# Rounding the queries on ScalarE instead of GpSimd in a fused attention and expert kernel

**Profiler page.** The page is one execution under the profiler, slowest core; times in us unless marked ns, Lnnn a source line. Parts: engine busy times, 40 slices in busy tenths (PEclk is TensorE's granted clock), DMA queues, the critical chain, the costliest instruction groups (busy, mean ns, idle before and its releaser), DMA issues.

```text
span 656.7 us, 13818 instructions
## 1 busy us (share of the span) xinstructions
PE 600.8 (91%) x3787; PEld 520.1 (79%) x3788; DVE 453.4 (69%) x1432; ACT 400.2 (61%) x1095; POOL 413.8 (63%) x503
## 2 busy tenths in 40 slices
PE   8899899999989999998999999999998999999940
PEld 6688788778768877876787787788797999999940
DVE  5768676876867687686768768787578555655626
ACT  3777676677577667756766775767544444444420
POOL 4998964696478469647846974775555644435430
PEclk9999999999999999999999999999999999999985
DMA  9221400000000000000000000001013222222229
GB/s 271 77 68 45 121 1 1 10 26 1 2 22 13 0 9 25 0 2 22 13 0 9 25 0 1 21 24 24 28 55 102 74 60 62 59 60 60 66 90 321
DMA packets 34856, 30.74 MB, mean 47 GB/s; under 512 B 4880, under 2 KB 31216, under 8 KB 34800
## 3 DMA queue, kind: packets, MB, share of 16 engines
q1 hardware_dynamic: 30160, 20.51, 11.2%
q0 software_dynamic: 4352, 8.99, 4.1%
q10 hardware_dynamic: 288, 0.66, 0.3%
HBM read 17.93 MB, written 12.21 MB: 46 GB/s over the span
## 4 chain that ended last, share of the span: by engine, by line
PE 50%; POOL 21%; DVE 12%; issue 10%; DMA 3%; ACT 3%; POOLq 0%; SPq 0%; DVEq 0%; ACTq 0%
POOL xs_dram L407 9%; PE bank L524 8%; PE bank L528 7%; PE bank L525 7%; PE bank L632 6%; PE bank L827 6%; POOL pr L429 5%; PE bank L653 3%; PE bank L816 3%; POOL qT L422 2%; POOL qT L420 2%; PE bank L657 2%; DVE pr L1110 1%; DVE qT_in L1098 1%; PE bank L649 1%
## 5 line engine op out<-in xcount | busy, mean ns | idle before, releaser
L912 ACT ACTIVATE pr<-pr,nmax 128x128 f32<-128x128 f32 (+3 forms) x256 | 141.8, 555 | 100.9 <-DVE nmax L1110 100.3
L429 POOL TENSOR_TENSOR pr<-pr,rinv 128x128 f32<-128x128 f32 (+2 forms) x192 | 115.4, 631 | 44.6 <-DVE rinv L1117 44.1
L499 POOL DMA_INDIRECT y_dram<-pr,wgu_in x72 | 69.1, 960 | 76.4 <-ACT pr L1005 71.4
L1110 DVE CUSTOM_DVE_ANT_0 pr<-bank,cst 128x128 f32<-128x128 f32 (+3 forms) x256 | 114.0, 487 | 4.1 <-PE bank L528 1.0
L632 PEld LDWEIGHTS bank<-cst,pr 128*128 128x128 f32 x640 | 75.5, 141 | 41.6 <-POOL pr L429 12.7
L632 PE MATMUL bank<-cst,pr 128*128 128x128 f32 x640 | 91.7, 275 | 10.3 <-POOL pr L429 7.7
L1098 DVE SCALAR_TENSOR_TENSOR qT_in<-bank,bq_sb,pe_sb 128x512 f32<-128x512 f32 x64 | 47.9, 749 | 61.5 <-PE bank L528 54.7
L422 POOL TENSOR_TENSOR qT<-qT_in,qT 128x512 fp32r<-128x512 f32 x64 | 82.1, 1283 | 5.2
L420 POOL CAST qT<-qT_in 128x512 fp32r<-128x512 f32 x64 | 39.8, 621 | 71.1 <-DVE qT_in L1098 70.2
L407 POOL DMA_INDIRECT xs_dram<-payload,slot x64 | 63.8, 997 | 17.7 <-issue 15.0
L1005 ACT ACTIVATE pr<-bank,wgu_in 128x128 f32<-128x128 f32 x72 | 26.5, 368 | 77.2 <-PE bank L827 77.2
(11 more groups left out here) (177 smaller groups left out, 1488.8 us busy)
## 6 DMA issues: line engine op xcount, KB each, us to landing
wgu_in<-xs_dram SPq DMA_DIRECT2D x72, 65.0 KB, 1.9
x_all<-L_attn_x SPq DMA_DIRECT2D x8, 256.0 KB, 5.4
out<-x_all SPq DMA_DIRECT2D x8, 256.0 KB, 6.0
wgu_in<-L_ffn_Wg SPq DMA_DIRECT2D x9, 176.0 KB, 2.3
wgu_in<-L_ffn_Wu SPq DMA_DIRECT2D x9, 176.0 KB, 2.6
wd_sb<-L_ffn_Wd SPq DMA_DIRECT2D x2, 576.0 KB, 6.3
y_dram<-pr,wgu_in POOLq DMA_INDIRECT x72
xs_dram<-payload,slot POOLq DMA_INDIRECT x64, 2.3
```

Of the source, the lines that this page charges most:

```text
L429: pool.tensor_tensor(p, p, rinv[:, h % 2, qt:qt + 1].broadcast_to((128, (qt + 1) * 128)), ALU.mult).then_inc(pool_pn, 1)
L499: pool.indirect_dma_start(y_dram[:, :], bass.IndirectOffsetOnAxis(ap=xs[:, i, D:D + 1].bitcast(I32), axis=0), ys[:, i, :], None).then_inc( ...
L912: act.activation(p, p, ACT.Exp, bias=nmax[:, h % 2, qt:qt + 1], scale=-1.0, accum_out=rsum[:, h % 2, qt:qt + 1]).then_inc(act_p, 1)
L1110: dve.tensor_tensor_reduce(out=pr[:, h % 2, PR[qt]:PR[qt + 1]], in0=s_bank[qt], in1=cst[:, C_MASK + T - w:C_MASK + T], scale=-SCALE, scala ...
```

**Old kernel.**

| | before |
|---|---|
| time, median of 3 runs | 658.05 us (657.57 to 658.83) |
| the profiled execution, its own time | 658.56 us |
| its span in the trace | 656.7 us |
| TensorE (PE) busy | 600.8 us, 91% |
| VectorE (DVE) busy | 453.4 us, 69% |
| GpSimd (POOL) busy | 413.8 us, 63% |
| ScalarE (ACT) busy | 400.2 us, 61% |
| shares of the chain that ended last | PE 50%, POOL 21%, DVE 12%, issue 10%, DMA 3%, ACT 3% |

**Reference program.**

```python
q = (x @ Wq + bq).reshape(Bsz, Tlen, NUM_HEADS, HEAD_DIM)
kv = x @ Wkv + bkv
k, v = (kv[..., :HEAD_DIM], kv[..., HEAD_DIM:])
...
q = q + pe[None, None, :, :]
k = k + pe[None, :, :]
scores = jnp.einsum('bhqd,bkd->bhqk', q, k) * scale
scores = jnp.where(causal[None, None, :, :], scores, jnp.finfo(scores.dtype).min)
probs = jax.nn.softmax(scores, axis=-1)
attn = jnp.einsum('bhqk,bkd->bhqd', probs, v)
...
gate = jax.nn.silu(jnp.einsum('th,ehi->tei', xf, Wg))
hidden = gate * jnp.einsum('th,ehi->tei', xf, Wu)
out = jnp.einsum('tei,eih,te->th', hidden, Wd, cw)
```

**Patch.** ScalarE makes the rounded part of the next head's queries, between its second and third exponential of the step. In an element's last step it makes that of the next element's head 0 instead, after it has rounded the next element's keys. GpSimd waits for ScalarE's semaphore instead of VectorE's and does only the subtraction.

```diff
--- before.py
+++ after.py
@@ -274,7 +274,7 @@
         pad_ready = sem("pad_ready"); pad_out = sem("pad_out"); pad_zero = sem("pad_zero")
         dve_step = sem("dve_step")
         act_whi = sem("act_whi"); dve_wlo = sem("dve_wlo"); ld_gu = [sem("ld_gu0"), sem("ld_gu1")]
-        pool_gu = sem("pool_gu"); pool_qh = sem("pool_qh"); pool_ql = sem("pool_ql"); act_kh = sem("act_kh")
+        pool_gu = sem("pool_gu"); act_qh = sem("act_qh"); pool_ql = sem("pool_ql"); act_kh = sem("act_kh")
         dve_kl = sem("dve_kl"); pool_step = sem("pool_step"); dve_xl = sem("dve_xl"); m_xTl = sem("m_xTl")
         dve_xn = sem("dve_xn"); dve_kT = sem("dve_kT"); dve_vw = sem("dve_vw"); dve_q = sem("dve_q")
         dve_negs = sem("dve_negs"); pool_pn = sem("pool_pn"); act_pn = sem("act_pn"); dve_ri = sem("dve_ri"); dve_pTl = sem("dve_pTl")
@@ -413,12 +413,8 @@
                 pool.wait_ge(xs_out, (b + 1) * (16 * SCATTERS))
                 pool.sem_inc(rows_free, 1)
 
-            def query_parts(b, h):
-                pool.wait_ge(dve_q, 8 * b + h + 1)
-                if not isinstance(b, int):
-                    passed(pool)
-                pool.tensor_copy(qT[0][:, h % 2, :], qT_in[:, h % 2, :]).then_inc(pool_qh, 1)
-                pool.wait_ge(pool_qh, 8 * b + h + 1)
+            def query_rest(b, h):
+                pool.wait_ge(act_qh, 8 * b + h + 1)
                 pool.tensor_tensor(qT[1][:, h % 2, :], qT_in[:, h % 2, :], qT[0][:, h % 2, :].bitcast(F32),
                                    ALU.subtract).then_inc(pool_ql, 1)
 
@@ -441,9 +437,9 @@
                 early = isinstance(b, int) and b < 2
                 for s in range(H):
                     if s < H - 1:
-                        query_parts(b, s + 1)
+                        query_rest(b, s + 1)
                     elif not last:
-                        query_parts(b + 1, 0)
+                        query_rest(b + 1, 0)
                     if not early and s < 3:
                         dispatch(b - 2, 3 * s, 3 * s + 2)
                     if early and b == 0 and s > 0:
@@ -469,7 +465,7 @@
             pool.memset(sparerows, 0.0).then_inc(pad_zero, 1)
             pool.wait_ge(pad_zero, 2)
             rstds(0, 0)
-            query_parts(0, 0)
+            query_rest(0, 0)
 
             pool.wait_ge(ld_o, LD_O)
             n, halves = H * D // 2, wo_in
@@ -913,6 +909,10 @@
                                bias=nmax[:, h % 2, qt:qt + 1], scale=-1.0,
                                accum_out=rsum[:, h % 2, qt:qt + 1]).then_inc(act_p, 1)
 
+            def queries(b, h):
+                act.wait_ge(dve_q, 8 * b + h + 1)
+                act.copy(qT[0][:, h % 2, :], qT_in[:, h % 2, :]).then_inc(act_qh, 1)
+
             def normalise(b, h):
                 act.wait_ge(dve_ri, 8 * b + h + 1)
                 p = pr[:, h % 2, PR[QT - 1]:PR[QT]]
@@ -948,6 +948,8 @@
                         project_x(b + 1)
                     exps(b, s, 0)
                     exps(b, s, 1)
+                    if s < H - 1:
+                        queries(b, s + 1)
                     exps(b, s, 2)
                     if s in (0, 1, 3, 4, 5):
                         values(b, {0: 0, 1: 2, 3: 4, 4: 6, 5: 7}[s])
@@ -957,6 +959,7 @@
                         evacuate(*one, 1)
                     if s == H - 1 and not last:
                         project_k(b + 1, 1 - odd)
+                        queries(b + 1, 0)
                     if has_one:
                         evacuate(*one, 2)
                     normalise(b, s)
@@ -976,6 +979,7 @@
             act.wait_ge(pe_wvT, 1)
             act.copy(wvT, o_bank[:, 0:D]).then_inc(act_wvT, 1)
             project_k(0, 0)
+            queries(0, 0)
             value_weights(0)
             value_weights(1)
             body(0, True, False, 0)
```

**Effect.** The edit cost 1.2% of the run time.

The changed kernel takes 666.50 us (median of 4 runs, 665.60 to 667.12) where the kernel before takes 658.44 us (median of 4, one run more than in the table above): a ratio of 1.0125, 95% interval 1.0105 to 1.0144. It is slower, and above the range of the prediction. The profiled execution of the change has a span of 663.8 us, 7.1 us longer than before.

What follows compares the result with a forecast made beforehand. TensorE sets the attention pace. Six elements add 1.2 to 4.2 us, element 0 gains 1.3 and loses 0.6, element 1 loses 1.2: +1.7 to +4.7, taken as +2.5, so 660.5 us (655.5 to 664.5).

Steps and rivals of the forecast that it cites:

- relief: Heads 1 and 2: GpSimd gains 0.7 us twice per element; TensorE wins back only waits of 0.3 to 0.4 us.
- step 6: Head 6: a loss of 0.6 us in element 0, where exponentials are the chain; no loss counted for later elements.
- step 0: Head 0: GpSimd 1.0 to 1.4 us late, value eviction 0.6 us late, TensorE loses about 0.7 us.
- element 0: First element: gains about 1.3 us at its start, where GpSimd is the chain, loses 0.6 us in head 6.
- first steps of elements 2 to 7: Heads 0 to 2 of six elements: net +0.2 to +0.7 us each, together +1.2 to +4.2 us.
- element 1: Second element: a loss of about 1.2 us, counted apart from the six elements.

**Why the prediction was wrong.**

The prediction was 660.5 us (655.5 to 664.5), slower with a chance of 0.60. The direction was right; the time was 666.5 us, 8.1 us above the kernel before where 2.5 us were forecast.

**The main cause.** The measured loss is the sum of two delays of TensorE less a relief. With the rounding of head 7 alone (made in step 6) given back to GpSimd the kernel took 661.1 us, with that of head 1 alone (made in step 0) 661.2 us, with both 654.9 us. So these two of eight heads cost 11.6 us, and moving the other six gained 3.5 us over the kernel before. Head 7's cost is VectorE held up by GpSimd's later subtraction; head 1's is ScalarE's copy ahead of a value eviction, and part of the relief lost with it. (A step is the work of one head; its length here is the time between the starts of one matmul of TensorE that occurs once for each head, and the first such start is called the first mark.)

**The step that failed: step 6 was left out of the sum, 5.4 us.** For the elements behind element 0 the prediction had no loss in step 6 at all, and gave no reason for that. ScalarE's copy, wedged behind two exponentials, starts GpSimd's subtraction there about 1 us later against VectorE's score work, at a time when VectorE runs its chain of small comparisons. The first of them with two operands in SBUF took 0.80 to 1.12 us in place of 0.20 us in each of elements 1 to 7, and ended with the subtraction. The chain ends in the reciprocal for which ScalarE waits before it can evict the normalised input, and TensorE waits for that: the step took 8.4 us in place of 7.6 to 7.8 us (in the last element 6.78 in place of 5.85), 5.0 us in all, and in each element as much more as the comparison. That this is GpSimd holding VectorE back, and not ScalarE's load, was shown from both sides: with ScalarE's copies alone and GpSimd as before, the step kept its 7.6 to 7.8 us; with ScalarE rounding ahead of its exponentials in this step, so that the subtraction was over before the comparison, the kernel took 660.7 us with the same work on ScalarE. The Trainium skill, "SBUF — State Buffer", section "SBUF: two separate sides", says that VectorE and GpSimd share a pair of SBUF ports under an exclusive lock, which a VectorE instruction with two SBUF inputs needs against a GpSimd one that reads SBUF, and that the second to start fully blocks. The traces agree: a VectorE tile that has one operand in PSUM took 0.56 us beside a subtraction, as it does without one, and the comparison, with both in SBUF, started 0.53 us into a subtraction of 1.28 us and ended 0.05 us after it.

**Without step 6 the sum came out near the forecast by luck.** Of the 7.4 us by which the two traces differ up to the last head, 2.4 us remain, where 2.5 us were forecast, but the terms do not match. For the first steps of elements 2 to 7 the forecast was a loss of 1.2 to 4.2 us; the traces show a gain of 0.6 us, with the fall of the clock in one of them counted in. For element 0 it was a gain of 0.7 us; 2.4 us were lost. For element 1 it was a loss of 1.2 us in head 0; that step took 6.98 us in both kernels.

**Step 0: the mechanism was right, and the size about right.** The prediction said that GpSimd would be 1.0 to 1.4 us late, the value eviction 0.6 us late, and TensorE 0.7 us late. GpSimd's subtraction ended 0.95 us later and the eviction started 0.53 us later, and TensorE lost 0.53 us (7.10 to 7.63 us) in the elements without a fall of the clock. What bound was the value eviction, with GpSimd's lateness close behind it: with the copy moved behind the eviction the value rest came in time again, but GpSimd came 1.1 us later still, TensorE waited 0.9 us for it, and the kernel took 667.3 us.

**The relief was sized too small.** The prediction let GpSimd win back only the waits of 0.3 to 0.4 us that the table of waits shows. The distances fell by 0.65 us (step 2 to 3) and about 0.3 us (step 1 to 2), 5.4 us over the kernel; with the roundings of heads 1 and 7 on GpSimd the two together fell by 1.2 to 1.3 us in elements 2, 4 and 6. A wait in that table shows less than the delay. In the kernel before, step 2 to 3:

```profile
203.79 0.40 PE L528 MATMUL bank<-wvo_sb,xnT 128*128 128x512 f32 x1
204.61 0.98 PE L632 MATMUL bank<-cst,pr 128*128 128x128 f32 x7 [0.43 <-POOL pr L429]
```

The changed kernel:

```profile
208.67 0.40 PE L524 MATMUL bank<-wvo_sb,xnT 128*128 128x512 f32 x1
208.91 0.93 PE L628 MATMUL bank<-cst,pr 128*128 128x128 f32 x7
```

The start that waits for GpSimd moved from 0.82 to 0.24 us behind the start ahead of it, 0.58 us, where the wait is given as 0.43 us: it is counted from the given end of the matmul, 0.40 us behind its start, and the next would have started before that end.

**A delay in step 0 is also paid back in part.** This the forecast did not have. With ScalarE's copies added and GpSimd left as before, step 0 to 1 was 0.5 us longer and step 1 to 2 0.5 us shorter in elements 2, 4 and 6, since TensorE, late already, no longer had to wait for GpSimd: its waits for GpSimd's probabilities fell from 7.7 to 3.1 us. So the gain of 5.4 us is not GpSimd's relief alone. That the relief is real is shown by the 654.9 us with heads 1 and 7 on GpSimd, where step 0 was not longer.

**Element 0 went the other way.** A gain of 1.3 us was forecast at its start, less 0.6 us later; 2.4 us were lost, 1.8 us of it before the first mark. TensorE did come to its wait for the first value rest 0.6 us earlier, at 16.71 us instead of 17.29 us, but it stood there for 2.1 us instead of 1.4 us, and the lower clock followed. In the kernel with ScalarE rounding head 7 ahead of its exponentials, which is the same up to there, TensorE waited the same 2.1 us, the clock stayed at 1.00, and the first mark came only 0.2 us later than before. So most of the 1.8 us is the clock of that execution.

**The clock was not in the sum.** The changed kernel runs short stretches at the lower of TensorE's two levels (1.2 GHz, not 2.4), where the profiled run of before shows none outside its end. The granted clock of 18 to 24 us and of 188 to 194 us of the changed kernel is 0.72, in the column behind POOL:

```profile
18.00:24.00 6.00, 5.20 (x20) 4.59 (x21) 4.00 (x13) 2.95 (x9) 2.90 (x4) 0.72 0.33 92
...
188.00:194.00 6.00, 4.22 (x18) 3.40 (x17) 2.65 (x8) 4.87 (x13) 4.68 (x6) 0.72 0.07 22
```

The first follows a wait of 2.09 us, the second two waits of 1.46 and 1.78 us with 1.2 us between them:

```profile
187.62 0.55 PE L628 MATMUL bank<-cst,pr 128*128 128x128 f32 x3 [1.46 <-DVE nmax L1114]
...
190.60 0.79 PE L520 MATMUL bank<-wvo_sb,xnT 128*128 128x512 f32 x1 [1.78 <-DVE vwl L1097]
191.19 0.63 PE L521 MATMUL bank<-wvo_sb,xnT 128*128 128x512 f32 x1
```

There a 512-column matmul takes 0.63 us where others take 0.40 us. A clock 0.28 lower over 6 us is 1.7 us of work at most, in each of the two. In the second place the step took 12.02 us against 10.03 us before: 0.5 us of it is the late eviction, some 1.4 us the clock. The waits alone don't tell whether the clock falls: at 307.62 us of the same execution waits of 1.37 and 1.79 us were followed by a clock of 1.00, and with heads 1 and 7 on GpSimd it fell there behind waits of 1.53 and 1.26 us. How often a kernel falls into this differs between executions, so its whole share in the medians was not settled.

**Open.** Step 4 to 5 of the last element grew from 6.73 to 7.29 us, in the change and also with ScalarE's copies alone (7.17 us). TensorE waits 0.35 us there for VectorE's `payload`, for which it did not wait before. Why that comes late was not looked for.

**What to carry to other kernels.**

When an operation moves to another engine, ask of each place in the loop what the new engine does right behind it and when its reader can now start; an average relief hides that two of eight places can cost more than it brings. A handed-over instruction also shifts its neighbour in time: look at what runs beside the shifted one, above all VectorE instructions with two SBUF operands beside GpSimd. Here six of the eight roundings, moved together, were worth 3.5 us, and the other two cost 11.6 us where the change put them. One of the two cost nothing more once it stood elsewhere: with head 7's rounding on ScalarE ahead of its exponentials the kernel took 660.7 us, with it on GpSimd 661.1 us. Last, two waits of one engine in neighbouring steps are not to be added up before asking whether the first delay swallows the second.

**What the runs showed of the hardware.**

- A VectorE instruction of 128x36 with two SBUF operands, 0.20 us by itself, took 0.80 to 1.12 us when it started during a GpSimd subtraction of 1.28 us, and ended about 0.05 us after it, in all seven elements. VectorE's tiles with one operand in PSUM kept their time beside a subtraction (0.56 us for 128x384, 0.69 us for 128x512), and so did a reduction with one SBUF operand (128x36, 0.19 us).
- The length of TensorE's waits did not decide by itself whether the lower clock followed (matmuls of 0.63 us for 0.40 us). A wait of 2.1 us was followed by it in the changed kernel and not in the one with head 7's rounding ahead of ScalarE's exponentials; waits of 1.46 and 1.78 us close together were, and 1.37 and 1.79 us, in the same execution, were not. In the kernel before, waits of up to 1.9 us were not.
- Of GpSimd's two instructions, the rounding takes 0.61 us and the subtraction 1.28 us; ScalarE's copy takes 0.60 to 0.62 us, or about 0.5 us from start to start when others queue behind it.
